# A three-layer graph attention network on one core: scores of three groups in the prologue by TensorE, and the first step reordered

**Profiler page.** One profiled execution on the slowest core, in us unless ns is written; L12 is line 12 of the kernel. 1 busy time (PEld: TensorE's weight loads), 2 busy tenths in 40 slices (PEclk: granted clock), 3 DMA queues, 4 the chain that ended last, 5 costly groups with the idle time before them and its releaser, 6 DMA issues.

```text
span 1273.4 us, 26883 instructions
## 1 busy us (share of the span) xinstructions
PE 1235.3 (97%) x7940; PEld 1117.2 (88%) x7940; DVE 1153.7 (91%) x2988; ACT 1061.3 (83%) x1938; POOL 573.9 (45%) x536
## 2 busy tenths in 40 slices
PE   4789999999999999999999999999999999999997
PEld 3678898888899989999999999998999999999996
DVE  7899999999999899989998999899989998998766
ACT  5689899898988898888888888888888888888853
POOL 1334445444544444445344434443555555455543
PEclk9899999999999999999999999999999999999999
DMA  7112111111200004000000000000111121112112
GB/s 205 60 42 59 35 34 41 58 33 33 92 9 9 10 18 121 9 8 17 8 8 8 17 8 9 15 12 10 43 49 42 43 72 50 41 55 61 42 34 83
DMA packets 58187, 51.05 MB, mean 40 GB/s; under 512 B 13456, under 2 KB 51216, under 8 KB 58128
## 3 DMA queue, kind: packets, MB, share of 16 engines
q1 hardware_dynamic: 44880, 38.17, 10.0%
q10 hardware_dynamic: 13248, 12.16, 3.5%
HBM read 41.83 MB, written 8.48 MB: 40 GB/s over the span
## 4 chain that ended last, share of the span: by engine, by line
PE 73%; DVE 11%; issue 9%; POOL 3%; ACT 2%; DVEq 1%; DMA 0%; ACTq 0%; POOLq 0%
PE F L1038 32%; PE U L1013 32%; PE T L988 5%; PE T L997 3%; DVE junk L594 1%; DVE Glo L710 1%; PE T L981 1%; DVE st L606 1%; DVE xs L757 1%; POOL Hlo L372 1%; POOL rs L354 1%; DVE xs L749 1%; DVE st L699 1%; POOL Glo L377 1%; DVE r L692 1%
## 5 line engine op out<-in xcount | busy, mean ns | idle before, releaser
L1038 PE MATMUL F<-W2hi,Ghi 128*128 128x256 f32 x1536 | 443.6, 289 | 5.8 <-DVE Glo L710 5.8
L1038 PE MATMUL F<-W2lo,Ghi 128*128 128x256 f32 x1536 | 429.5, 280 | 0.0
L1038 PE MATMUL F<-W2hi,Glo 128*128 128x256 f32 x1536 | 429.1, 279 | 0.0
L501 ACT ACTIVATE G<-U,b1c 128x512 f32<-128x512 f32 x384 | 264.5, 689 | 156.3 <-PE U L1013 152.5
L377 POOL TENSOR_TENSOR Glo<-G,Ghi 128x512 fp32r<-128x512 f32 x96 | 134.9, 1405 | 417.6 <-ACT Ghi L503 417.6
L1038 PEld LDWEIGHTS F<-W2hi,Ghi 128*128 128x128 f32 x1536 | 290.3, 189 | 22.3 <-issue 8.7
L1038 PEld LDWEIGHTS F<-W2lo,Ghi 128*128 128x128 f32 x1536 | 290.4, 189 | 12.9
L1038 PEld LDWEIGHTS F<-W2hi,Glo 128*128 128x128 f32 x1536 | 290.1, 189 | 0.0
L710 DVE TENSOR_TENSOR Glo<-G,Ghi 128x512 fp32r<-128x512 f32 x288 | 199.4, 693 | 85.1 <-ACT Ghi L503 84.8
L503 ACT ACTIVATE Ghi<-U,b1c 128x512 fp32r<-128x512 f32 x384 | 263.6, 686 | 0.0
L1013 PE MATMUL U<-Hhi,W1hi 128*128 128x512 f32 x768 | 244.7, 400 | 2.6 <-ACT Hhi L522 2.6
(11 more groups left out here) (86 smaller groups left out, 1811.0 us busy)
## 6 DMA issues: line engine op xcount, KB each, us to landing
t<-sj_dram ACTq DMA_DIRECT2D x45, 256.0 KB, 3.2
xs<-in_x_dram SPq DMA_DIRECT2D x16, 512.0 KB, 4.3
xin<-in_x_dram SPq DMA_DIRECT2D x15, 512.0 KB, 3.8
out_dram<-xs SPq DMA_DIRECT2D x15, 512.0 KB, 4.6
adjin<-in_adj_dram SPq DMA_DIRECT2D x16, 256.0 KB, 2.8
W1raw<-in_L_gnn_W_dram SPq DMA_DIRECT2D x3, 1024.0 KB, 9.6
W2raw<-in_L_gnn_W_dram SPq DMA_DIRECT2D x3, 1024.0 KB, 12.0
rows<-in_L_gnn_attn_w_dram SPq DMA_DIRECT2D x3, 256.0 KB, 6.5
```

What stands on the lines that cost most here:

```text
L501: nc.scalar.activation(G[:, c % 2, :], U[:, c % 2, :], ACT.Gelu, bias=b1c[:, l, c:c + 1]).then_inc(gelu_done, 1)
L1038: last = nc.tensor.matmul(F[:, p, b, d0:d0 + D], g[:, toks], w[:, c, :], start=(c == 0 and q % PER == 0 and at_ == 0), stop=(c == KH - 1 a ...
```

**Timings so far.**

- median of 3 runs: 1275.88 us (1274.69 to 1276.33)
- profiled execution: 1275.52 us, its span 1273.4 us
- PE (TensorE matmul) busy: 1235.3 us, 97%
- DVE (VectorE) busy: 1153.7 us, 91%
- ACT (ScalarE) busy: 1061.3 us, 83%
- POOL (GpSimd) busy: 573.9 us, 45%
- mean granted TensorE clock: 0.991
- chain that ended last: PE 73%, DVE 11%, issue 9%

**Reference program.**

```python
x = node_features                          # relu(layernorm(input)), 64 x 128 x 256
for l in range(3):
    si = x @ attn_w[l, :d]                 # two dot products for each node
    sj = x @ attn_w[l, d:]
    scores = si[:, :, None] + sj[:, None, :] + attn_b[l]
    scores = where(scores >= 0, scores, 0.2 * scores)
    scores = where(mask, scores, -inf)
    attn = softmax(scores, axis=-1)
    agg = einsum('bij,bjd->bid', attn, x)
    h = layernorm(x + agg, g1[l], beta1[l])
    ff = gelu(h @ W1[l] + b1[l]) @ W2[l] + b2[l]     # 256 -> 1024 -> 256
    x = layernorm(h + ff, g2[l], beta2[l])
return input + x
```

**Modification.** For the groups 1 to 3 the dot products leave VectorE. `transpose_x` transposes the 128 x 256 inputs on TensorE (8 transposes a group), `copy_xT` on ScalarE moves the result from PSUM to a buffer that is free at the time, `dots_pe` multiplies it with the two attention vectors (8 matmuls of two columns), and `take_s` on VectorE moves the 128 x 8 results into `sij`. The attention vectors come once more, transposed, by a new small DMA (`aT`). Group 3 no longer sends its scores through DRAM: `sj_rows` puts them into PSUM and `scores` reads them, as for the groups before. The order of the prologue, of the DMA issues and of step 0 is rewritten on all engines, and VectorE's step 0 becomes a function of its own (`first_body`). The diff, without the declarations of the buffer `aT` and of four semaphores:

```diff
@@ -288,18 +293,20 @@
             load_aw(0, s_const)
             load_adj(0)
             sp.dma_start(ab[:, :], attn_b.partition_broadcast(P)).then_inc(s_ab, 16)
+            sp.dma_start(aT[:, :, :].rearrange("p a k -> p (a k)"), attn_w[0].rearrange("(c p) -> p c", p=P),
+                         allow_slow_non_contiguous=True).then_inc(s_at, 16)
             sp.dma_start(W1raw[:, :, :], W1[0].rearrange("(k p) f -> p k f", p=P)).then_inc(s_w1raw, 16)
-            sp.dma_start(W2raw[:, :, :], W2[0].rearrange("(c p) d -> p c d", p=P)).then_inc(s_w2raw, 16)
             load_x(2)
             load_adj(1)
+            sp.dma_start(W2raw[:, :, :], W2[0].rearrange("(c p) d -> p c d", p=P)).then_inc(s_w2raw, 16)
             for dst, src in ((g1c, g1), (be1c, beta1), (b1c, b1)):
                 sp.dma_start(dst[:, :, :], src.rearrange("l (k p) -> p l k", p=P),
                              allow_slow_non_contiguous=True).then_inc(s_const2, 16)
             load_x(3)
+            load_adj(2)
             load_rows(0, s_rows)
             load_aw(1, s_rows)
             load_rows(1, s_rows)
-            load_adj(2)
             load_adj(3)
             with sp.Fori(HEAD, ITEMS) as n:
                 load_x(n)
@@ -379,8 +386,8 @@
 
             rstd(0, mv0, in_mv, ve0, rs0, in_rs)
             rstd(1, mv0, in_mv, ve0, rs0, in_rs)
+            rstd(2, mv0, in_mv, ve0, rs0, in_rs)
             rstd1(0)
-            rstd(2, mv0, in_mv, ve0, rs0, in_rs)
             rstd(3, mv0, in_mv, ve0, rs0, in_rs)
 
             def output(n, g):
@@ -438,18 +445,18 @@
             def add_si(n, p):
 
                 act.wait_ge(s_copied, n + 1)
-                act.wait_ge(sj_loaded, 16 * (n - 2))
+                act.wait_ge(sj_loaded, 16 * (n - 3))
                 for q in range(GPI):
                     nc.scalar.activation(t[:, :, q], t[:, :, q], ACT.Identity, bias=ssc[:, p, q:q + 1]).then_inc(t_ready, 1)
 
             def store_sj(n, g):
                 act.wait_ge(dots_done, 2 * GPI * (n + 1))
-                after(act, sj_loaded, 16 * (n - 3))
+                after(act, sj_loaded, 16 * (n - 4))
                 nc.scalar.dma_start(sj_dram, sij[:, g, GPI:2 * GPI]).then_inc(sj_stored, 16)
 
             def load_sj(n):
 
-                act.wait_ge(sj_stored, 16 * (n - 2))
+                act.wait_ge(sj_stored, 16 * (n - 3))
                 act.wait_ge(exp_done, GPI * n)
                 nc.scalar.dma_start(t[:, :, :].rearrange("p j q -> p (j q)"),
                                     sj_dram.rearrange("j q -> (j q)").partition_broadcast(P)).then_inc(sj_loaded, 16)
@@ -458,6 +465,12 @@
                 act.wait_ge(et_ready, n + 1)
                 after(act, agg_ready, BANKS * n)
                 nc.scalar.copy(eT[:, :, :], rows_e[:, 1, :].rearrange("p (q j) -> p q j", q=GPI)).then_inc(et_copied, 1)
+
+            def copy_xT(n, rows_x, xT):
+
+                act.wait_ge(xt_psum, n)
+                after(act, s_psum, n - 1)
+                nc.scalar.copy(xT[:, :, :], rows_x[:, :, :]).then_inc(xt_copied, 1)
 
             def normalise1(n, rt=r):
 
@@ -507,13 +520,15 @@
             features(0)
             features(1)
             w1_hi_part(0, 0, KH)
+            copy_xT(1, F[:, 0, :, :], G)
             exps(0)
             copy_eT(0)
             w2_hi_part(0, 0, KH)
             exps(1)
+            features(2)
             copy_eT(1, U)
-            nc.scalar.activation(warm[:, :], epsc[:, :], ACT.Gelu)
             normalise1(0, xin)
+            copy_xT(2, F[:, 0, :, :], G)
             act.wait_ge(s_const2, 16 * CONSTS2)
             for k in range(KD):
                 act.wait_ge(ht_psum, k + 1)
@@ -521,19 +536,35 @@
                     act.wait_ge(ht_first, 1)
                 nc.scalar.activation(Hhi[0][:, k, :], F[:, 1, k, :], ACT.Identity, bias=be1c[:, 0, k:k + 1],
                                      scale=g1c[:, 0, k:k + 1]).then_inc(h_act, 2)
-            features(2)
+            nc.scalar.activation(warm[:, :], epsc[:, :], ACT.Gelu)
+            features(3)
 
             def body(l, i, p):
                 n, nxt, far, last = at(l, i, 0), at(l, i, 1), at(l, i, 2), at(l, i, 3)
                 for c in range(KH):
                     gelu(n, l, c)
                     start = l == 0 and isinstance(i, int) and i == 0
-                    if c == 1 and start:
-                        features(3)
+                    if start:
+                        if c == 2:
+                            act.wait_ge(h_lo, KD)
+                            copy_xT(3, T, hT)
+                            normalise1(nxt)
+                        if c == 3:
+                            act.wait_ge(s_psum, 3)
+                            affine_h(nxt, 0, 1)
+                        if c == 4:
+                            exps(far)
+                        if c == 5:
+                            copy_eT(far)
+                        if c == 6:
+                            features(4)
+                        if c == KH - 1:
+                            exps(last)
+                        continue
                     if c == 1:
                         if last_of_layer(l, i):
                             w1_hi_part(l + 1, 0, 2)
-                        if first_of_layer(l, i) and not start:
+                        if first_of_layer(l, i):
                             w2_hi_part(l, 4, 5)
                     if c == 2 and nxt is not None:
                         normalise1(nxt)
@@ -543,22 +574,20 @@
                         if nxt is not None:
                             affine_h(nxt, layer(l, i, 1), 1 - p)
                     if c == 4:
-                        if start:
-                            exps(far)
                         if last is not None:
                             load_sj(last)
                         if input_group(l, i, 4) is not None:
                             features(input_group(l, i, 4))
                     if c == 5:
+                        if far is not None:
+                            copy_eT(far)
                         if last is not None:
                             add_si(last, 1 - p)
                         if last_of_layer(l, i):
                             w1_hi_part(l + 1, 2, 5)
-                        if first_of_layer(l, i) and not start:
+                        if first_of_layer(l, i):
                             w2_hi_part(l, 5, KH)
                     if c == 6:
-                        if far is not None:
-                            copy_eT(far)
                         if last_of_layer(l, i):
                             w1_hi_part(l + 1, 5, 7)
                             w2_hi_part(l + 1, 0, 4)
@@ -596,6 +625,13 @@
                             op1=ALU.mult, accum_out=sij[:, g, a * GPI + q:a * GPI + q + 1]).then_inc(dots_done, 1)
 
 
+            def take_s(n, rows_s):
+
+                dve.wait_ge(s_psum, n)
+                nc.vector.tensor_scalar(sij[:, n, :].rearrange("p (a q) -> p a q", a=2),
+                                        rows_s.rearrange("p (q a) -> p a q", a=2), 1.0, None,
+                                        ALU.mult).then_inc(dots_done, 2 * GPI)
+
             def statistics0(n):
                 if isinstance(n, int) and n < HEAD:
                     dve.wait_ge(s_x[n], 16)
@@ -803,48 +839,78 @@
             mask(0)
             big_mask(0)
             scores(0, T)
-            dots(1, 1, 0)
-            copy_s(1, 1, 1, 0)
             mask(1)
             big_mask(1)
+            take_s(1, F[:, 1, 1, 0:2 * GPI])
+            copy_s(1, 1, 1, 0)
+            statistics0(2)
+            dve.wait_ge(in_bn, GPI * 3)
+            aggregate0(2)
+            scores(1, U)
+            minus_mean(2)
             reciprocal(0)
-            scores(1, U)
             residual(0, 0, xin)
             statistics1(0, xin)
             dve.wait_ge(bn1, GPI)
             aggregate1(0)
-            w1_lo(0, 0, 2)
-            statistics0(2)
-            w1_lo(0, 2, 4)
-            dve.wait_ge(in_bn, GPI * 3)
-            aggregate0(2)
+            w1_lo(0, 0, 4)
             w1_lo(0, 4, KH)
-            mask(2)
-            big_mask(2)
-            minus_mean(2)
-            dve.wait_ge(s_const2, 16 * CONSTS2)
-            first_h()
             statistics0(3)
             dve.wait_ge(in_bn, GPI * 4)
             dve.wait_ge(in_nmr, 3)
             aggregate0(3)
-            reciprocal(1)
-            residual(1, 1)
-            dve.wait_ge(mv1_done, GPI)
-            statistics1(1)
-            dve.wait_ge(bn1, GPI * 2)
-            dve.wait_ge(rs1_steps, 2)
-            aggregate1(1)
-            w2_lo(0, 0, 2)
-            dots(2, 2, 0)
+            mask(2)
+            big_mask(2)
+            dve.wait_ge(s_const2, 16 * CONSTS2)
+            first_h()
+            take_s(2, U[:, 1, 0:2 * GPI])
             copy_s(2, 2, 0, 0)
             minus_mean(3)
-            mask(3)
+            w2_lo(0, 0, 2)
+            reciprocal(1)
+
```

(119 more changed lines are left out.)

**Outcome.** New time over old: 1.0056, so slower.

The kernel after takes 1283.19 us, median of 4 runs (1281.9 to 1284.45), against 1276.11 us for the kernel before beside it. The ratio is 1.0056, with a 95% interval of 1.0041 to 1.0072: 7 us slower.

A forecast was written before the change was run, and what follows sets the result against it. It took VectorE to bound the prologue and TensorE the running pipeline, VectorE close behind. About 6.5 us net off VectorE less 1 us given back made 5.5 us saved, 1270.4 us, 8 in 10 between 1266.5 and 1275.0.

The forecast's parts named there:

- The sum: Prologue and step 0: net about 6.5 us off VectorE, less 1 us, gives 5.5 us saved, 1270.4 us.
- the prologue hung on VectorE: Before 70 us TensorE is mostly idle (5.50 us busy from 60 to 70), so VectorE time saved should reach the end.
- ScalarE's copies of 128x1024: Prologue: ScalarE gains three copies, some 1.2 us each, at twice the 594 ns of the 128x512 copy.
- that allowance: Step 0 may start up to 1 us later, from ScalarE's copies and group 3 inputs ahead of the first GELU.
- The moves of the results: Prologue, added on VectorE: three small moves at about 0.23 us, like the add on four columns, 0.7 us together.
- little room to catch up: After the prologue: VectorE, at 98%, could not follow, so a larger lead of TensorE would not be kept; no size.
- The strongest other side: Prologue: ScalarE becomes the new chain, first chunk 3 us later, 1278 us; slower by over 0.2% was given 0.09.

**Why the prediction was wrong.**

The prediction said 1270.4 us, 5.5 us faster. The kernel took 1283.19 us, 7 us slower.

**What failed: that the change acts in the prologue and in step 0 alone, and the steady step stays what it was.** The sum had no term for the steps behind. The main cause of the outcome is the new 16-byte buffer aT: it is declared in the middle, between ident and xin, and moves by 32 bytes all buffers behind it, among them those that TensorE reads in every step. With that most W1 chunks (the six matmuls of W1 for 128 hidden channels) took 1.40 instead of 1.37 us and most W2 chunks (twelve matmuls) 1.42 instead of 1.39, and a step in layers 1 and 2 took 25.6 us instead of 25.26. Of the 13.3 us lost over 45 steps, 10.2 us fell in the last 30; the 1.0 us of the first is no part of it, since with aT declared last 0.9 us were lost there too. The cause is shown from both sides: an unused buffer in that place, with not one instruction changed, made the kernel before 12.7 us slower (ratio 1.0097, 1.008 to 1.0114), and moving the declaration of aT to the end made the changed kernel 14.6 us faster. 7 us gained ahead and 14 us lost behind give the 7 us slower that was measured.

**What was right: the prologue hung on VectorE, and time taken off it can reach the end.** TensorE was 5.50 us busy between 60 and 70 us before and 9.52 after, and step 1 reached its transposes 7.5 us earlier. With the new buffer declared last, so that all others keep their addresses, the same instructions take 1268.62 us, a gain of 7.2 us (ratio 0.9947, interval 0.993 to 0.9963). Forecast for this part were 5.5 us.

**Its terms.** ScalarE's copies of 128x1024 were put at 1.2 us each and took 1.0. Step 0 was to start up to 1 us later; its first W1 matmul starts at 38.12 us instead of 37.25, so that allowance was about right. The moves of the results were put at 0.23 us and took 0.16 to 0.17. What the sum left out is the clock of TensorE: in the kernel before it idled for 3.92 us, the granted clock behind that was down to 0.56, and the two chunks that then led the chain took 2.12 and 2.45 us, some 1.8 us more than the 1.39 and 1.37 of such chunks at a clock of 1.00, an estimate from these rows that no run tests alone. With aT declared last the clock reads 1.00 there. In step 1 of that kernel VectorE was 4.6 us ahead of the kernel before, and TensorE 7.7. That the whole gain came out near 5.5 us is therefore partly luck, since the sum counted VectorE's time alone.

**What failed to the other side: that VectorE, 98% busy, leaves little room to catch up, so that a larger lead of TensorE would not be kept.** With the addresses of before TensorE's lead went from 7.7 us in step 1 to 6.8 in step 2, was 6.0 in step 5, and was 6.8 again in the last step. VectorE's own lead grew from 4.6 to 6.6 us within layer 0, although it was 98% busy there (98.00 of 100 us).

**The strongest other side did not come.** It was seen in ScalarE's copies making a new chain in the prologue, with the first chunk 3 us later, at 1278 us. ScalarE is indeed 9.96 of 10 us busy between 60 and 70 us, but the first chunk starts only 0.9 us later and the lead was won all the same. A time on that side was measured, for another reason.

**A part of the change that the prediction did not weigh** was the move of the transposes of e and of the eT copy from chunk 6 to chunk 5 in every step. Done alone it measured nothing (ratio 0.9994, 0.9984 to 1.0003), and undone in the changed kernel it left it slow (1281.6 us).

**What stays open** is by what rule the address acts. The buffers concerned are among those from xin to Glo; junk and the small ones behind it are not, at 32 bytes (1275.64 us with these alone moved). G, Ghi and Glo cost 9.7 us at 32 bytes and, moved together with the small ones, 12 us at 64 (1285.06 and 1287.61 us), and all from xin on cost 12.7 and 13.9 us (1288.53 and 1289.53 us). Hhi and Hlo moved by 32 bytes with G and what is behind it by 64 cost most, 16.6 us (1291.94 us). So it is not a matter of multiples of 64 bytes. When G and what is behind it had moved by 64, the W1 chunks took 1.39 to 1.40 us too, though neither Hhi, Hlo nor W1 had moved, so a chunk is not slowed by its own operands alone. The address alone does not set the pace either: in the kernel before, the chunks between the transposes of e and the aggregation take 1.40 and 1.42 us at the fast addresses. Whether TensorE's reads meet those of another engine, or its own weight loads, was not tested. Displacements above 64 bytes, and Hhi and Hlo, xin, r, hres and hT, or G without Ghi and Glo, by themselves, were not tried.

The Trainium skill, page "SBUF — State Buffer", section "Operand start alignment", says that an operand must start at a multiple of its element size, and that this is about legality, not speed. All addresses here are multiples of 32 bytes and all kernels ran; what the runs add is that two legal placements can be 1% apart in time.

The granted clock does not tell the two paces apart: it reads 1.00, the level of 2.4 GHz, in the windows of 600 to 700 us of both kernels, and the chunks of 1.37 and 1.40 us at the same granted clock show that the difference comes from elsewhere. The Trainium skill, page "TensorE: Matmul & The Clock Gate", section "What's actually happening", puts a gate on that clock which follows how busy the engine has been. The traces agree with it: 1.00 where TensorE is 100% busy in both kernels, and 0.56 behind its idle time of 3.92 us in the kernel before.

**What to carry to other kernels.**

A new buffer can change the pace of a kernel that TensorE bounds, through the places of the buffers declared behind it. Declare it last, so that the others keep their addresses. Look at the distance between matmuls in the steady part before and after, not at the busy share, which is 100% in both. When a change confined to one stage moves the total by more or to the other side, compare milestones stage by stage. A constant extra per step far from the edit can come from placement, and padding the old kernel by as many bytes, with no instruction changed, tests that. If a tuned kernel depends on its placement, a gain or loss of 1% in it may be placement alone, and the addresses should be held fixed in such comparisons.

**What the runs showed of the hardware.**

- The time of fp32r matmuls in steady flow depends on where buffers lie in SBUF. Six 128x512 matmuls took mostly 1.37 to 1.38 us in one placement and up to 1.40 in others, twelve 128x256 ones mostly 1.39 and up to 1.44. Each of five displacements of 32 or 64 bytes that touched G, Ghi and Glo was slower than the addresses of before, by 9.7 to 16.6 us of 1276.
- A displacement by 32 bytes of buffers that TensorE does not read (junk and behind) changed nothing: 1275.64 beside 1275.65 us.
- At one and the same placement, that of the kernel before, the chunks between the transposes of e and the aggregation took 1.40 and 1.42 us, where most others took 1.37 and 1.39.
- The transposes in fp32 (0.44 us for four) and the aggregation (1.73 us for eight matmuls) took the same in the kernels before and after.
- Behind 3.92 us of idle time TensorE's granted clock was down to 0.56, near the level of 1.2 GHz, between 70.4 and 72.9 us, and six 128x512 matmuls took 2.45 us, where they take 1.37 at a clock of 1.00.
